# Edges down the columns of the list instead of along its rows

## The diff under test

The helper that lays an edge array out puts edge `e` in column `e // 128`, row `e % 128`, where it was row `e // 392`, column `e % 392`. It is used for `src`, `dst` and `et`, and through `by_column` for `src_t` and `dst_t`, which hold the same edges with each column in a run. The program that the chip runs is unchanged.

```diff
     def edges(name, fill):
         v = np.full(P * C, fill, np.int32)
         v[:E] = inputs[name]
-        return v.reshape(P, C)
+        return np.ascontiguousarray(v.reshape(C, P).T)
 
     def by_column(name):
         v = np.full((CODED, P), NP, np.int32)
         v[:C] = edges(name, NP).T
```

## The computation

```python
src = randint((50000,), 0, 3125); dst = randint((50000,), 0, 3125)
_o = argsort(dst, stable=True)
src, dst = src[_o], dst[_o]
edge_type_8 = randint((50000,), 0, 8)
...
# first graph layer: one row of t per edge, summed by target
t = einsum('nd,rdo->rno', h, weight)
agg = segment_sum(t[edge_type_8, src], dst, num_segments=3125)
...
# second graph layer: row, col = src, dst
deg = segment_sum(ones, row); denom = maximum(deg, 1)[:, None]
H = relu(X @ W_root + segment_sum(X[col], row) / denom @ W_neigh + b)
gg = segment_sum(abs(H[row] - H[col]) ** 2, row) / denom
```

## The kernel as it stood

| | before |
|---|---|
| median of three runs | 2694.82 us |
| the profiled execution: time, span | 2694.86 us, 2693.0 us |
| granted TensorE clock, mean | 0.887 |
| TensorE matmul busy | 2100.0 us (78%) |
| GpSimd busy | 1385.8 us (51%) |
| VectorE, ScalarE busy | 996.7 us, 903.1 us |

### Its profile

How to read it: one execution, slowest core, us unless ns; L and a number is a source line. 1 busy time by engine, 2 the same in 40 slices (tenths; PEclk the granted TensorE clock), 3 DMA queues, 4 the chain that set the end, 5 groups by cost and what they waited for, 6 DMA issues and landing times.

```text
span 2693.0 us, 32265 instructions
## 1 busy us (share of the span) xinstructions
PE 2100.0 (78%) x9542; PEld 1246.2 (46%) x9543; DVE 996.7 (37%) x2282; ACT 903.1 (34%) x1949; POOL 1385.8 (51%) x1151
## 2 busy tenths in 40 slices
PE   2999699999996377766766772729999999995794
PEld 1544334444335255544544551328873444442573
DVE  6999544444444511111111114502233222125334
ACT  4777366666652011111111110314443222221331
POOL 0388677777776677877777776730000000000573
PEclk9999689899995699888888986869999999997897
DMA  3563567754447322222222224145542332312235
GB/s 117 201 143 104 205 232 276 264 172 147 116 100 173 67 18 19 22 19 19 20 18 20 19 20 109 1 114 205 196 171 98 108 108 93 107 65 104 74 97 177
DMA packets 160073, 291.92 MB, mean 108 GB/s; under 512 B 75285, under 2 KB 112936, under 8 KB 149983
## 3 DMA queue, kind: packets, MB, share of 16 engines
q1 hardware_dynamic: 69215, 208.21, 22.3%
q0 software_dynamic: 90752, 82.34, 16.6%
HBM read 200.26 MB, written 92.08 MB: 109 GB/s over the span
## 4 chain that ended last, share of the span: by engine, by line
PE 44%; POOL 25%; DVE 10%; DMA 9%; issue 8%; ACT 2%; SPq 2%; DVEq 0%; POOLq 0%; ACTq 0%
POOL links L499 19%; PE ps L935 14%; PE ps L933 8%; PE ps L882 6%; DMA arena<-rel_table,gidx 5%; PE ps L896 3%; PE ps L894 3%; DVE arena L1201 2%; DMA links<-shared,perm_pos 2%; PE ps L970 2%; PE ps L988 2%; POOL results L518 2%; POOL arena L487 2%; PE ps L838 2%; POOL hn L512 2%
## 5 line engine op out<-in xcount | busy, mean ns | idle before, releaser
L499 POOL DMA_INDIRECT links<-shared,perm_pos x392 | 619.7, 1581 | 198.1 <-issue 105.7
L512 POOL DMA_INDIRECT hn<-hn_table,tok_rows x112 | 110.4, 986 | 757.4 <-DVEq L1475 714.8
L487 POOL DMA_INDIRECT arena<-rel_table,gidx x416 | 405.2, 974 | 136.1 <-issue 76.8
L935 PE MATMUL ps<-arena 128*128 128x512 bf16 x1875 | 422.2, 382 | 12.0 <-DVE arena L1340 10.6
L637 ACT ACTIVATE ps<-ps,code_of 128x512 f32<-128x512 f32 x400 | 264.7, 662 | 201.5 <-PE ps L896 201.5
L882 PE MATMUL ps<-arena 128*128 128x256 f32 x832 | 283.1, 427 | 51.2 <-DMA arena<-rel_table,gidx 34.4
L984 PE MATMUL ps<-arena,hn 114*128 x560 | 171.8, 466 | 175.1 <-DVE hn L1524 169.0
L965 PE MATMUL ps<-arena,hn 128*128 x896 | 273.4, 458 | 29.2 <-issue 28.3
L935 PEld LDWEIGHTS ps<-arena 128*128 128x128 f16 x1875 | 180.2, 98 | 235.1 <-DVE arena L1340 21.2
L1304 DVE TENSOR_TENSOR hn<-hn,ps 128x256 f32 x416 | 175.2, 421 | 279.3 <-PE ps L882 178.7
L933 PE MATMUL ps<-arena 128*128 128x257 bf16 x1875 | 206.8, 273 | 57.9 <-ACT arena L713 57.9
(11 more groups left out here) (230 smaller groups left out, 2465.8 us busy)
## 6 DMA issues: line engine op xcount, KB each, us to landing
arena<-links SPq DMA_DIRECT2D x50, 1600.0 KB, 6.6
links<-arena SPq DMA_DIRECT2D x25, 1600.0 KB, 6.6
rel_table<-arena SPq DMA_DIRECT2D x25, 1024.0 KB, 4.1
arena<-in_w SPq DMA_DIRECT2D x32, 341.0 KB, 4.4
arena<-results SPq DMA_DIRECT2D x16, 640.0 KB, 8.4
arena<-rel_table,gidx POOLq DMA_INDIRECT x416, 2.9
links<-shared,perm_pos POOLq DMA_INDIRECT x392, 3.0
hn_table<-hn SPq DMA_DIRECT2D x9, 640.0 KB, 3.9
```

Source lines behind the costliest of these rows:

```text
L487: pool.indirect_dma_start(gath[k % (2 * GB)], None, rel_table[:, :], bass.IndirectOffsetOnAxis(ap=gidx[:, k:k + 1], axis=0),).then_inc(gat ...
L499: pool.indirect_dma_start(links[:, :], bass.IndirectOffsetOnAxis(ap=link_i[:, k:k + 1], axis=0), shared[:, k:k + 1], None, compute_op=ALU.add,
L935: last = pe.matmul(ps[:, n % 2, :], lhsT, parts[:, :, part, c, 0:D], start=start, stop=stop)
```

## A guess before measuring

The prediction took GpSimd's issuing of indirect DMAs (scatter, then links) and 45 waits for landings to set the end. Zero change on issuing, scatter and landings gave 2695 us, range 2684 to 2710 us.

## On the chip

About level: a run takes 0.41% more time than it did.

The changed kernel takes 2704.85 us at the median of six runs (2701.12 to 2706.72), against 2693.48 us for the kernel before: ratio 1.0041, 95% interval 1.0028 to 1.0054, so 7.5 to 14.5 us slower. The profiled execution, at 2706.72 us, is the slowest of the six.

The account below looks back on a forecast made before the run.

Parts of the forecast that it names:

- No change is likeliest: Whole kernel: 2695 us, with chance 0.66 of staying within 0.2% of the time before.
- a chance of 0.21: Whole kernel: the chance given to its being slower by over 0.2%.
- all landings unchanged at 3.0 us: Adding of links: each landing stays at 3.0 us, against 2.8 at best, so at most 9 us to win.
- the sum of changes is zero: Whole chain: 0 us on 619.7 us of issuing links, 0 us on the scatter, 45 waits for a landing unchanged.
- the 45 landings: Adding of links: 45 waits of GpSimd for a landing, worth 92.4 us in all before the change.
- the landing behind the last issue: End of adding links: last landing at 1788.9 us, after which the dense stage begins; no change was put on it.
- The way to slower: Adding of links: neighbouring addresses collide in memory, landings grow from 3.0 to 3.6 us, 27 us more, 2722 us in all.
- The scatter: Scatter of columns 0 to 111 into sorted_edges: 112 issues of 1306 ns, paced by the issuing engine; change 0 us.

## Looking back

### Why the prediction came out as it did

**The main cause.** The kernel adds each column of 128 edges into a matrix of links in HBM by one indirect DMA. The 50,000 edges leave 176 places of the 392 columns empty, and an empty place adds zero to a word of a spare area, the dump. The changed layout packs these places into the last two columns: 48 at the foot of one, and the whole of the very last. Their 176 adds go to one run of 704 bytes, and the last landing (the time from the issue until the DMA is done) took 8.62 us instead of 3.00. The dense stage of the second graph layer waits for it and for the load behind it (7.22 us instead of 6.59). With the dump words set 512 bytes apart in the changed kernel, the landing took 2.87 us and the kernel 2695.95 us, 1.0007 of the time before (0.9998 to 1.0017). With the real edges laid out as before and only the empty places packed, the landing took 8.14 us and the kernel 2701.59 us, 1.0028 (1.0019 to 1.0037).

**"No change is likeliest, 2695 us, range 2684 to 2710 us."** The measured 2704.85 us lies in the range, but the kernel is slower by 0.41% (0.28 to 0.54%), which was given a chance of 0.21. That the range held is owed to its width: the wait that grew stands in no term of the prediction.

**The step that failed: all landings unchanged at 3.0 us, so the sum of changes is zero.** The prediction followed the real edges only. It did not ask where the 176 empty places go, though they move too: from one to a column, in 176 columns, into one full column and part of another. It also priced only the 45 landings that GpSimd sits idle for between batches of four columns. The wait that grew is none of these: it is the landing behind the last issue, 8.62 us instead of 3.00. The prediction named that landing as the point after which the dense stage begins, but put no change on it. What was lost there reached the end: 6.3 us arose between the last issue and the first dense matmul, and behind that the two executions stayed 11.5 to 12.0 us apart.

**The way to slower: neighbouring addresses collide in memory, and landings grow from 3.0 to 3.6 us at 45 waits, 27 us in all.** Neighbouring addresses did make a landing longer, so the kind of mechanism was right, but the place was wrong. For real edges it was not seen: with the edges laid down the columns and the empty places left one to a column, the 45 waits took 90.5 us (92.4 before) and the kernel 2695.00 us, 1.0007 (0.9998 to 1.0016). A column of real edges, with some eight target rows and random sources, is not near enough; the 176 words in 704 bytes are.

**The scatter, which writes each edge of the first 112 columns to its rank in a sorted list, costs nothing.** This held. Its last issue started at 270.8 us against 269.8 us, and the first gather at 280.6 against 280.1 us, although 16 words of a column now fall side by side in a row of the list. Those are plain writes and not adds, so they do not contradict the landing above.

**What stays open.** The landing and the load account for 6.25 us in the changed kernel, the full loss is 7.5 to 14.5 us. In its profiled execution another 5.2 us had been lost before the last adding of links was issued, at 1791.1 us. In the four executions that keep the edges down the columns without the one packed run (dump words 512 or 64 bytes apart, in runs of 64 bytes, or empty places left one to a column) this issue stood at 1784.8 to 1787.2 us, and before the change at 1785.9 us, so the layout of the real edges does not bring it regularly. Whether it is scatter between executions was not settled. Nor was it settled why words side by side are slow to land.

### What to carry to other kernels

When a layout is changed, follow the padding as well as the data: empty places that are cheap when strewn can become one full unit of work at the worst spot, here the last one before a stage that waits for everything. Padding that has to be written somewhere should get targets that lie apart; here 64 bytes between the words brought the landing back to 2.88 us. Leaving it out of the transfer was not tried. A landing is priced by the wait that it ends: here the 5.6 us stood behind the last issue and delayed the dense stage. In the middle of a stage they might be hidden, but no run shows that.

### What the runs showed of the hardware

The last indirect DMA that adds 128 single words took 2.86 to 3.00 us to land when the words were strewn or at least 64 bytes apart, 3.10 us when they lay in eight runs of 64 bytes, and 8.14 and 8.62 us when they were 512 bytes in one piece. In these last two kernels the DMA just ahead of it, with 48 words in the 192 bytes next to that piece, took 5.7 us (3.1 us before the change), so the longer landing may hold a remainder of it. In the changed kernel the extra time is not in the packets, which had ended 5.6 us before the landing. In the three kernels with words side by side the large load right behind took 7.22 to 7.39 us, against 6.50 to 6.59 us in the others, even where the landing itself was hardly longer (3.10 us).
